# Where the gathers of a routed expert layer are issued, and a new order of the head

### Which function is being tuned?

```python
x = x + attend(layernorm(x), softmax((ctx @ Wq.T + bq) @ (ctx @ Wk.T + bk).T))
n = layernorm(x)                                  # 1024 tokens x 256
scores = softmax(n @ gate_w.T)                    # 1024 x 16
_, indices = top_k(scores, 4)
y = sum over the 4 experts e of a token: scores[e] * ((silu(n @ w1[e].T + b1[e]) * (n @ w3[e].T + b3[e])) @ w2[e].T + b2[e])
z = (silu(n @ sw1.T + sb1) * (n @ sw3.T + sb3)) @ sw2.T + sb2     # inner width 352
x = x + y + z
```

### What does the change do?

Four things are changed. (1) 12 gathers are issued first instead of 14; then, for each tile, blocks 12 to 19 are gathered 12 ahead, and blocks 20 and later 8 ahead. (2) The two norms are done by VectorE from mean and inverse deviation in one operation a tile, instead of by ScalarE with a shift that GpSimd computed. (3) TensorE begins with 20 products of 128x128 by 128x256 bf16 on zeros. (4) The work of the head stands in a new order on all engines; ScalarE gets one activation more, a Silu on a tiny operand, ahead of its first Silu of the shared expert.

```diff
-GATHERS, AHEAD = 8, 14
+GATHERS, EARLY, LATER = 8, 12, 8
+WARM = 20
...
# GpSimd, inverse_std
                 pool.wait_ge(ready, b + 1)
-                pool.tensor_scalar(minus_mean[:, tiles], moments[:, tiles, 0], -1.0, None, ALU.mult)
-                pool.tensor_scalar(shifted_[:, tiles], moments[:, tiles, 1], EPS, None, ALU.add).then_inc(shift_done, 1)
+                pool.tensor_scalar(shifted[:, tiles], moments[:, tiles, 1], EPS, None, ALU.add).then_inc(shift_done, 1)
                 pool.wait_ge(shift_done, b + 1)
-                pool.tensor_tensor(result_[:, tiles], shifted_[:, tiles], minus_half[:], ALU.pow).then_inc(done, 1)
-                pool.wait_ge(done, b + 1)
-                pool.tensor_tensor(shift_[:, tiles], minus_mean[:, tiles], result_[:, tiles],
-                                   ALU.mult).then_inc(all_done, 1)
+                pool.tensor_tensor(result_[:, tiles], shifted[:, tiles], minus_half[:], ALU.pow).then_inc(done, 1)
...
# GpSimd, the tiles
-            for t in range(AHEAD):
+            for t in range(EARLY):
                 gather(t)
             pool.wait_ge(goal_ready, 1)
 
             def tile(j, slot, par):
-                if j + AHEAD < BLOCKS:
-                    gather(j + AHEAD)
+                if j + EARLY < BRING:
+                    gather(j + EARLY)
+                if BRING <= j + LATER < BLOCKS:
+                    gather(j + LATER)
                 scatter(j, slot)
...
# VectorE
+            dve.memset(nothing, 0.0).then_inc(blank, 1)
             dve.wait_ge(ca_in, 16)
             dve.wait_ge(cb_in, 16)
+            dve.wait_ge(warmed, 1)
...
+            def normalise(b, src, mom, inv, dst, ready, done):
+                dve.wait_ge(ready, b + 1)
+                for t in (2 * b, 2 * b + 1):
+                    ins = dve.tensor_scalar(dst[:, t, :], src[:, t, :], mom[:, t, 0:1], inv[:, t:t + 1],
+                                            ALU.subtract, ALU.mult)
+                ins.then_inc(done, 1)
...
             residual(0)
+            divide(2)
+            first_norm(3)
             residual(1)
+            divide(3)
+            second_norm(0)
+            second_norm(1)
             low_part(0)
+            low_part(1)
             residual(2)
-            low_part(1)
             residual(3)
+            second_norm(2)
+            step(0, 0)
+            second_norm(3)
             low_part(2)
             link(choose(0))
-            mark_chosen(0)
...
# ScalarE, ahead of gate_step(0, 0)
+            act.wait_ge(consts, 1)
+            act.activation(primer[:], minus_half[:], ACT.Silu)
...
# TensorE
+            pe.wait_ge(blank, 1)
+            for n in range(WARM):
+                ins = pe.matmul(bank[:, 7, 0:2 * P], nothing[:, 0:P], nothing, start=True, stop=True)
+            ins.then_inc(warmed, 1)
             pe.wait_ge(ca_in, 16)
...
+            turn_xn(0)
+            turn_prob(0)
+            turn_xn(1)
+            attend(0)
+            turn_prob(1)
+            turn_xn(2)
+            attend(1)
+            turn_prob(2)
+            turn_xn(3)
+            attend(2)
+            turn_prob(3)
             turn_xn2(0)
             turn_xn2(1)
+            attend(3)
             gate(0)
+            enter_h1(0)
             gate(1)
+            enter_h3(0)
+            turn_xn2(2)
+            enter_h1(1)
             flip(0)
...
```

More of the change, by code:

```diff
@@ L108, in build @@
         rstd2 = sb("rstd2", [P, TT])
-        shift = sb("shift", [P, TT])
-        shift2 = sb("shift2", [P, TT])
-        minus_mean = sb("minus_mean", [P, TT])
         minus_half = sb("minus_half", [P, 2])
+        primer = sb("primer", [P, 2])
         neg_max = sb("neg_max", [P, TT])
@@ L194, in build @@
         earlier = flat_xg[:, 0:E * E].rearrange("p (e f) -> p e f", e=E)
+        nothing = flat_xg[:, 0:P].bitcast(BF16)
         before = flat_xg[:, E * E:2 * E * E].rearrange("p (e f) -> p e f", e=E)
@@ L206, in build @@
         e_raw_in = [sem(f"e_raw_in{n}") for n in range(WRING)]
-        shifted, shifted2 = sem("shifted"), sem("shifted2")
+        blank, warmed = sem("blank"), sem("warmed")
         consts, stat_ready, eps_ready, rstd_ready, stepped = (
@@ L316, in _, with inverse_std @@
             pool.wait_ge(consts, 1)
-            def inverse_std(b, moments, shifted_, result_, shift_, ready, shift_done, done, all_done):
+            def inverse_std(b, moments, shifted, result_, ready, shift_done, done):
                 tiles = slice(2 * b, 2 * b + 2)
                 pool.wait_ge(ready, b + 1)
-                pool.tensor_scalar(minus_mean[:, tiles], moments[:, tiles, 0], -1.0, None, ALU.mult)
-                pool.tensor_scalar(shifted_[:, tiles], moments[:, tiles, 1], EPS, None, ALU.add).then_inc(shift_done, 1)
+                pool.tensor_scalar(shifted[:, tiles], moments[:, tiles, 1], EPS, None, ALU.add).then_inc(shift_done, 1)
                 pool.wait_ge(shift_done, b + 1)
-                pool.tensor_tensor(result_[:, tiles], shifted_[:, tiles], minus_half[:], ALU.pow).then_inc(done, 1)
-                pool.wait_ge(done, b + 1)
-                pool.tensor_tensor(shift_[:, tiles], minus_mean[:, tiles], result_[:, tiles],
-                                   ALU.mult).then_inc(all_done, 1)
+                pool.tensor_tensor(result_[:, tiles], shifted[:, tiles], minus_half[:], ALU.pow).then_inc(done, 1)
             def first_std(b):
-                inverse_std(b, mv, veps, rstd, shift, stat_ready, eps_ready, rstd_ready, shifted)
+                inverse_std(b, mv, veps, rstd, stat_ready, eps_ready, rstd_ready)
             def second_std(b):
-                inverse_std(b, mv2, veps2, rstd2, shift2, stat2_ready, eps2_ready, rstd2_ready, shifted2)
+                inverse_std(b, mv2, veps2, rstd2, stat2_ready, eps2_ready, rstd2_ready)
             def split_low_up(c):
@@ L339, in split_low_up @@
                                    ALU.subtract).then_inc(up_ready, 1)
[L341 to L347, removed]
+            for b in range(B):
+                first_std(b)
             pool.wait_ge(cb_in, 16)
@@ L354, in _ @@
                                ALU.subtract).then_inc(small_lo, 1)
+            second_std(0)
+            second_std(1)
             pool.wait_ge(small_lo, 2)
             split_low_up(0)
-            for b in range(B):
-                second_std(b)
             split_low_up(1)
+            pool.wait_ge(q_done, TH)
+            pool.wait_ge(k_done, TH)
+            pool.memset(weigh_t, 1.0).then_inc(ones_set, 1)
+            second_std(2)
             split_low_up(2)
+            second_std(3)
             last_result = pool.to_reg(CH * P - 1)
@@ L397, in _, with copy_q @@
             act.wait_ge(ca_in, 16)
-            for n in range(TH):
+            def copy_q(n):
                 act.wait_ge(q_done, n + 1)
@@ L411, in split_up @@
                 act.copy(w_hi[:, c, :], raw[:, c, W1:W2]).then_inc(up_hi, 1)
[L413 to L424, removed]
             def copy_xn(b):
@@ L440, in copy_prob @@
                 act.copy(prob_t[:, b], bank[:, 4 + b, :].rearrange("p (k l) -> p k l", k=2)).then_inc(pt_copied, 1)
[L442 to L459, removed]
             def copy_xn2(b):
@@ L479, in gate_step @@
                                bias=raw[:, i % SC, BIAS:BIAS + 1]).then_inc(silu_ready, 1)
[L481 to L499, removed]
             def high_weights(e):
@@ L506, in high_weights, with copy_goal, exp_weights @@
                 act.copy(split[:, e, 0, :], e_raw[:, e % WRING, :]).then_inc(t_w_hi, 1)
+            def copy_goal():
+                act.wait_ge(goal_turned, 1)
+                act.copy(goal_t[:], bank[0:BLOCKS, PICK, GOAL_T]).then_inc(goal_copied, 1)
+            def exp_weights():
+                act.wait_ge(shift_ready, 1)
+                act.activation(lg_exp[:], lg_exp[:], ACT.Exp)
+                act.activation(weight[:], weight[:], ACT.Exp).then_inc(weight_exp_done, 1)
+            copy_q(0)
+            split_small()
+            copy_q(1)
+            softmax_exp(0)
+            copy_xn(0)
+            softmax_exp(1)
+            copy_prob(0)
+            copy_xn(1)
+            softmax_exp(2)
+            copy_prob(1)
+            copy_xn(2)
+            softmax_exp(3)
+            split_up(0)
+            copy_prob(2)
+            copy_xn(3)
+            split_up(1)
+            copy_prob(3)
+            copy_xn2(0)
+            copy_xn2(1)
+            split_up(2)
+            act.wait_ge(consts, 1)
+            act.activation(primer[:], minus_half[:], ACT.Silu)
+            copy_logits(0)
+            gate_step(0, 0)
+            copy_logits(1)
+            copy_xn2(2)
+            high_weights(0)
+            copy_flipped(0)
+            copy_flipped(1)
+            copy_xn2(3)
+            copy_logits(2)
             gate_step(1, 1)
+            copy_flipped(2)
+            copy_logits(3)
             gate_step(2, 0)
+            copy_flipped(3)
+            high_weights(1)
```

(105 more changed lines are left out.)

### What does the profiler show before the change?

One profiled execution on the slowest core, in us unless ns is written; L12 is line 12 of the kernel. 1 busy time (PEld: TensorE's weight loads), 2 busy tenths in 40 slices (PEclk: granted clock), 3 DMA queues, 4 the chain that ended last, 5 costly groups with the idle time before them and its releaser, 6 DMA issues.

```text
span 313.4 us, 4130 instructions
## 1 busy us (share of the span) xinstructions
PE 227.0 (72%) x1065; PEld 184.2 (59%) x1065; DVE 130.6 (42%) x394; ACT 95.9 (31%) x246; POOL 96.2 (31%) x122
## 2 busy tenths in 40 slices
PE   4877779998999966335643565346539999999586
PEld 1556557876889955224431444234428999998363
DVE  0873665767688832110111011101135555554075
ACT  1695641033556641011100110011003434343700
POOL 0445320057557220222022201221165344334200
PEclk9999798979999995677567766776578999999879
DMA  7901278214878830111011101110013223210396
GB/s 271 337 0 36 68 176 177 52 50 155 284 245 277 253 112 18 36 50 33 17 34 50 43 9 34 50 47 17 21 67 102 85 86 103 85 53 34 132 347 226
DMA packets 21544, 33.46 MB, mean 107 GB/s; under 512 B 3248, under 2 KB 16568, under 8 KB 21435
## 3 DMA queue, kind: packets, MB, share of 16 engines
q1 hardware_dynamic: 17443, 23.86, 24.7%
q0 software_dynamic: 3792, 8.40, 8.2%
q10 hardware_dynamic: 288, 0.93, 0.8%
HBM read 20.72 MB, written 8.26 MB: 92 GB/s over the span
## 4 chain that ended last, share of the span: by engine, by line
PE 64%; DMA 14%; issue 7%; POOL 5%; DVE 5%; ACT 4%; SPq 1%; POOLq 0%; DVEq 0%
PE bank L1127 19%; PE bank L1148 15%; DMA results<-spare,goal_i 10%; PE bank L968 6%; PE bank L1119 4%; PE bank L1137 4%; PE bank L992 4%; POOL blocks L368 4%; PE bank L1112 3%; DMA arena<-results 3%; PE bank L944 2%; PE bank L1039 1%; ACT arena L416 1%; DMA ca<-const_a 1%; ACT arena L435 1%
## 5 line engine op out<-in xcount | busy, mean ns | idle before, releaser
L368 POOL DMA_INDIRECT blocks<-rows,fetch_i x32 | 31.7, 991 | 123.4 <-PE bank L1112 99.2
L842 DVE COPY spare<-bank 128x256 f32<-128x256 f32 x47 | 19.9, 423 | 116.9 <-DMA results<-spare,goal_i 106.2
L1119 PE MATMUL bank<-btab,spread 128*128 128x352 f32 x47 | 22.3, 475 | 61.8 <-DVE spread L819 61.8
L375 POOL DMA_INDIRECT results<-spare,goal_i x47 | 47.6, 1014 | 43.3 <-DVE spare L842 36.0
L1148 PE MATMUL bank<-arena,spare 88*128 x188 | 57.6, 438 | 0.0
L1127 PE MATMUL bank<-split,xg_hi 128*128 x188 | 54.7, 377 | 2.5 <-issue 0.9
L529 ACT ACTIVATE spare<-bank 128x176 f32<-128x176 f32 x47 | 14.9, 317 | 120.4 <-PE bank L1127 120.3
L1119 PEld LDWEIGHTS bank<-btab,spread 128*128 128x128 f32 x47 | 10.0, 214 | 64.9 <-DVE spread L819 64.9
L1127 PEld LDWEIGHTS bank<-split,xg_hi 128*128 128x128 f32 x188 | 37.8, 222 | 7.4 <-issue 7.4
L1148 PEld LDWEIGHTS bank<-arena,spare 88*128 88x128 f32 x188 | 38.4, 227 | 4.4 <-issue 0.2
L1127 PE MATMUL bank<-split,xg_lo 128*128 x94 | 34.4, 366 | 0.0
(11 more groups left out here) (152 smaller groups left out, 273.6 us busy)
## 6 DMA issues: line engine op xcount, KB each, us to landing
xg<-blocks SPq DMA_DIRECT2D x47, 128.0 KB, 2.0
spare<-w_in SPq DMA_DIRECT2D x16, 352.0 KB, 4.3
arena<-results SPq DMA_DIRECT2D x8, 512.0 KB, 8.1
arena<-w_in SPq DMA_DIRECT2D x1, 2816.0 KB
spare<-wpack SPq DMA_DIRECT2D x3, 385.0 KB, 7.7
blocks<-xr SPq DMA_DIRECT2D x4, 256.0 KB, 6.7
rows<-blocks SPq DMA_DIRECT2D x4, 256.0 KB, 2.2
out_rows<-x SPq DMA_DIRECT2D x8, 128.0 KB, 3.5
```

Of the source, the lines that this page charges most:

```text
L368: pool.indirect_dma_start(out=blocks[:, t % BRING, :], out_offset=None, in_=rows[:, :], in_offset=bass.IndirectOffsetOnAxis(ap=fetch_i[:, ...
L375: pool.indirect_dma_start(out=results[:, :], out_offset=bass.IndirectOffsetOnAxis(ap=goal_i[:, j:j + 1], axis=0), in_=result[:, slot, :], ...
L842: dve.tensor_copy(result[:, slot, :], bank[:, DOWN + par, 0:D]).then_inc(t_result, 1)
L1119: pe.matmul(dst, spread[:, slot, :], btab[:, :], start=True, stop=False)
```

### How long did it take before?

| what | before |
|---|---|
| time, median of 3 (lowest, highest) | 315.06 us (314.07, 317.81) |
| the profiled execution: its time / its span | 315.2 us / 313.4 us |
| mean granted TensorE clock | 0.841 |
| busy in the span: PE / DVE / ACT / POOL | 227.0 / 130.6 / 95.9 / 96.2 us |
| chain that ended last: PE / DMA / issue / POOL | 64% / 14% / 7% / 5% |

### Faster or slower?

The edit saved 29.9% of the run time.

| | before | after |
|---|---|---|
| time, median (lowest, highest) | 315.11 us (314.07, 317.81) | 221.75 us (219.15, 222.21) |
| the profiled execution: its time / its span | 315.2 / 313.4 us | 221.82 / 219.9 us |
| mean granted TensorE clock | 0.841 | 0.953 |

The ratio is 0.7011, 95% interval 0.6942 to 0.708. The change makes the kernel faster by 93 us, where 99 us were forecast: 221.75 us lies in the range of 208 to 224 us.

The account below looks back on a forecast made before the run. Before, each gather waiting on POOL for TensorE's transpose held up a ready scatter whose ring slot TensorE needed; afterwards TensorE bounds at 2.43 us a tile. 315.1 - 94.4 (tiles) - 5 (head) = 216 us, range 208 to 224.

Parts of the forecast that it names:

- second term: Head of the kernel: norms without ScalarE and the POOL step, and better placed fillers, give back some 5 us net.
- first term: Expert tiles: 12 periods of 10.30 us, while gathers 20 to 31 are issued, become 2.43 us each, saving 94.4 us.
- fillers placed better: Head: part of the estimated 5 us; TensorE's idle 4.7 us in 30 to 45 us and 2.0 us in 60 to 84 us.
- priced at up to 1 us of cost: Head: the products on zeros cost at most 1 us, already taken off the some 5 us net.
- feared path to a slower kernel: Tiles and head: all 12 long periods stay, VectorE's norms add some 6 us, 321 us; slower by over 2%: chance 0.01.

### Why was the prediction right on the time and wrong on the head?

The main cause: in the kernel before, 12 gathers, each waiting for TensorE to transpose a tile, stood on GpSimd in front of a scatter whose result was ready, and TensorE could not reach that transpose before the scatter had given back a place in the result ring of four. One tile passed in each turn of 10.30 us instead of 2.43 us. Issuing the gathers of block 20 and later 8 tiles ahead instead of 14 ended this. From the fourth to the last tile the kernel took 198.7 us before and 104.6 us after. With the gathers placed anew and nothing else changed it took 221.0 us, beside 221.75 us for the whole change and 315.0 us before.

The time of 221.75 us lies in the range of 208 to 224 us, but 216 us were forecast, and nearly all of the difference is the second term of 5 us, which did not come: the range was wide enough to hold the miss.

The first term, 12 periods of 10.30 us becoming tiles of 2.43 us, was forecast at 94.4 us and measured at 94.1 us. It came out so close because both lengths stood in the same trace: the loop before already ran at 2.43 us a tile wherever no gather was left, with the same products and the clock at 1.00, and the idle time of the gather line named both the number of waits, 12, and what ended them. The mechanism behind it, a wait in a circle through the ring, was tested by the distance. With 14 ahead a turn of 10.30 us passed one tile; with 13 ahead a turn of 10.13 us passed two, and the stage was 31.7 us longer than with 8; with 12 ahead a turn of 8.6 us passed three, and the stage was 5.6 us longer. A hint bears on such a gap: in the Trainium skill, "Perfetto Trace Analysis", section Identifying Performance Opportunities, Optimization Strategy, the same gap repeating on an engine that should be saturated can mean that there is not enough SBUF or PSUM for the next tile, by the number of buffers or the size of tiles. The trace agrees in part: TensorE waited, through VectorE, for a place in the ring, but the gap vanished with the ring still at four places, since what kept the places full was the order of one queue.

The low granted clock in the stalled stretch (0.67) got no term of its own, rightly, since the 10.30 us already held it. With the gathers alone moved it was 1.00 in the tiles.

The second term failed: a new head with fewer steps and fillers placed better was to give back some 5 us. Up to the fourth tile the profiled execution of the whole change was 0.5 us longer than the one before, and the time with the gathers alone, 221.0 us, is that of the whole change within the spread. The step that failed is "fillers placed better": the idle time of TensorE in the old head was read (4.7 us and 2.0 us), but where the new order puts its waits was not followed. TensorE's wait for the split of the gate weights and biases, harmless in front of the second norm's transposes, now stood in front of the first norm's, while GpSimd made that split only behind all four first deviations. That cost 5.3 us of waiting at once. With that wait moved behind attention (and GpSimd's own wait for the split two operations up), the kernel took 213.2 us, 8.5 us less than the whole change and 7.7 us less than with the gathers alone. So the new head does hold a gain, larger than the 5 us forecast; one misplaced wait covered it. Two things went together with the 5.3 us, and the surplus is read from them and not tested: the granted clock of the next two stretches, 0.81 and 0.90, was 1.00 in both without the gap, and VectorE's idle time of 5.1 us for the exponentials was gone. How the 8.5 us divide was not measured.

The products on zeros were priced at up to 1 us of cost, without a reason. In the trace they are a gain of 1.2 us at VectorE's row maximum: the two query products took 3.16 us without them and 1.88 us with them. The granted clock of 1.00 in the first 13 us shows no slow start; the durations do. In the time nothing of it can be seen (221.3 us without, 221.75 us with). Another cost stands close by with and without the zeros: ScalarE loads its activation table only once the first query product is done, which now comes behind both key products, and TensorE waits 1.3 us for ScalarE (0.9 us without the zeros). The load took 1.28 us; the Trainium skill, "ScalarE: Activation LUTs", section What ACT_TABLE_LOAD costs, states about 1283 ns for the load, and the trace agrees. No kernel with the load moved out of this path was run.

The feared path to a slower kernel, a later gather still held behind an unsent scatter, did not come: one wait of 0.3 us is left.

### What carries over to other kernels?

Read each engine's issue order as a queue: an operation that waits for a far consumer must not stand in front of one that this consumer needs, and a distance that is merely "as early as possible" can close such a circle through a ring. Its price falls steeply with the distance: here the loss was 94.1 us with the gathers 14 ahead, 31.7 us with 13, 5.6 us with 12, all beside 8 ahead, where it was over. So issue a transfer as late as its data are needed, with a margin, and not as early as its buffer seems to allow; how much later than 8 ahead would still do was not measured. The queue has a rate of its own too: with the circle gone, GpSimd needed 2.60 us for the gather and the scatter of a tile, and TensorE 2.43 us for the tile. Over 12 such tiles the lag is 2 us, which TensorE hardly felt; over many more, by this estimate, the queue would set the pace. When a program is reordered, look for each bare wait that moved with its neighbours, and ask what the first operation behind it really needs.

### What did the runs show of the hardware that was not expected?

The granted clock of the profile's rows doesn't show a slow start: it is 1.00 for the first 13 us of the kernel with zeros and of the one without, while a query product took 0.87 us in the one and 1.72 us in the other. The factor of two is that of the two clock levels, 2.4 and 1.2 GHz, and only the durations tell them apart there. The Trainium skill, "TensorE: Matmul & The Clock Gate", Part 1: The HAM clock gate, says that "the default state is throttled, and activity releases the throttle"; the durations agree.

One idle gap of 5.3 us on TensorE was followed by lower granted clocks (0.81, then 0.90) for two stretches of 16 to 17 us, and removing it brought more time back than the gap itself held, 8.5 us. Three more executions with the same gap had 0.76 to 0.79 in the first of these stretches and 0.90 to 1.00 in the second. The old head, without this gap, was not free of it either: 0.98 and 0.82 before, 0.93 and 0.77 with the gathers alone moved. So an idle gap early in a chain can be worth more than its length, and what it is worth has to be measured with the gap removed.
